# Attention: score products of several heads in one bank, and the causal mask as a product

**Trace summary.** How to read it: one execution, slowest core, us unless ns; L and a number is a source line. 1 busy time by engine, 2 the same in 40 slices (tenths; PEclk the granted TensorE clock), 3 DMA queues, 4 the chain that set the end, 5 groups by cost and what they waited for, 6 DMA issues and landing times. The chain is left out here.

```text
span 2336.8 us, 43530 instructions
## 1 busy us (share of the span) xinstructions
PE 2092.7 (90%) x12268; PEld 1464.7 (63%) x12268; DVE 1721.4 (74%) x4995; ACT 1365.5 (58%) x3316; POOL 1308.8 (56%) x1478
## 2 busy tenths in 40 slices
PE   4898999899899899899999999983399999999698
PEld 3554655555555555465556555642399999999587
DVE  3676687677678668668767767836488888888498
ACT  1265655655565565565555556563288887888454
POOL 2355464654764665666465476454577777777000
PEclk7899998999999999999889899995699999999899
DMA  6556556546565554655654556515122222222575
GB/s 176 127 135 142 118 115 149 126 106 150 127 135 128 135 122 118 156 118 116 149 123 109 140 124 146 115 39 213 26 74 74 76 75 76 74 74 69 182 243 168
DMA packets 190406, 284.46 MB, mean 122 GB/s; under 512 B 54072, under 2 KB 111056, under 8 KB 190032
## 3 DMA queue, kind: packets, MB, share of 16 engines
q1 hardware_dynamic: 168608, 236.43, 42.7%
q0 software_dynamic: 17152, 35.81, 5.0%
q10 hardware_dynamic: 4416, 9.44, 1.1%
HBM read 100.03 MB, written 37.90 MB: 59 GB/s over the span
## 5 line engine op out<-in xcount | busy, mean ns | idle before, releaser
L544 ACT ACTIVATE probs<-scores_T 128x512 f32<-128x512 f32 (+3 forms) x1536 | 654.4, 492 | 243.8 <-PE scores_T L433 240.7
L783 POOL TENSOR_SCALAR_AFFINE_SELECT probs<-probs 128x256 f32<-128x256 f32 x512 | 205.7, 410 | 522.4 <-ACT probs L544 519.4
L492 PE MATMUL ring<-k_stack,q_stack_b 96*128 96x512 f32 (+3 forms) x1024 | 396.3, 429 | 22.1 <-DVE neg_part L691 10.4
L691 DVE TENSOR_REDUCE neg_part<-ring 128x1 f32<-128x512 f32 x512 | 333.6, 685 | 97.6 <-PE ring L492 95.6
L433 PE MATMUL scores_T<-q_stack_b,k_stack 98*128 98x512 f32 (+3 forms) x1024 | 318.1, 387 | 45.4 <-ACT probs L544 44.5
L450 PE MATMUL o_ps<-probs,v_ones 128*17 128x512 f32 (+3 forms) x3072 | 341.8, 518 | 2.1 <-POOL probs L783 1.8
L492 PEld LDWEIGHTS ring<-k_stack,q_stack_b 96*128 96x128 f32 x1024 | 192.3, 196 | 227.4 <-issue 72.6
L696 DVE CUSTOM_DVE_ANT_0 ring<-ring,mask 128x384 f32<-128x384 f32 (+3 forms) x512 | 243.6, 508 | 113.5 <-PE ring L492 111.4
L696 DVE CUSTOM_DVE_ANT_0 ring<-ring,mask,neg_part 128x384 f32<-128x384 f32 (+3 forms) x512 | 260.5, 555 | 63.5 <-PE ring L492 63.3
L1107 ACT ACTIVATE o_sb<-ht_ps,ln_b,ln_g 128x128 f32<-128x128 f32 x544 | 217.9, 450 | 87.1 <-PE ht_ps L1056 86.6
L433 PEld LDWEIGHTS scores_T<-q_stack_b,k_stack 98*128 98x128 f32 x1024 | 186.3, 198 | 99.6 <-ACT probs L544 78.6
(11 more groups left out here) (190 smaller groups left out, 4552.8 us busy)
## 6 DMA issues: line engine op xcount, KB each, us to landing
u_rot<-u SPq DMA_DIRECT2D x128, 256.0 KB, 3.7
k_stack<-u_rot SPq DMA_DIRECT2D x128, 256.0 KB, 4.3
lat_w<-lat_split SPq DMA_DIRECT2D x32, 512.0 KB
q_stack_a<-u_rot SPq DMA_DIRECT2D x64, 256.0 KB
q_stack_b<-u_rot SPq DMA_DIRECT2D x64, 256.0 KB
k_stack<-u SPq DMA_DIRECT2D x64, 256.0 KB, 4.7
y<-y_rows SPq DMA_DIRECT2D x32, 512.0 KB, 6.7
x_raw<-in_xT SPq DMA_DIRECT2D x16, 512.0 KB, 5.3
```

The source lines that it names most:

```text
L492: nc.tensor.matmul(out[:, 0:k1 - k0], q_stack[qb // 4][0:3 * L, row_buf(n, qb // 4), h, P * (qb % 4):P * (qb % 4) + P], k_stack[0:3 * L, n ...
L544: nc.scalar.activation(probs[:, s % 2, h, cols], sc[(t + j) % 3][:, HALF - w:HALF], ACT.Exp).then_inc(exp_done, 1)
L691: nc.vector.tensor_reduce(neg_part[:, n % 2, part_col], src[:], AX_X, ALU.max, negate=True).then_inc(max_taken, 1)
L783: nc.gpsimd.affine_select(both, both, [[0, 2], [1, P]], ALU.is_ge, zero, base=0, channel_multiplier=-1).then_inc(kept, 1)
```

**Old kernel.**

| what | value |
|---|---|
| time, median of 3 runs | 2357.85 us (2346.51 to 2376.85) |
| profiled execution: span | 2336.8 us |
| TensorE products (PE) busy | 2092.7 us, 90% |
| weight loads (PEld) busy | 1464.7 us, 63% |
| VectorE (DVE) busy | 1721.4 us, 74% |
| ScalarE (ACT) busy | 1365.5 us, 58% |
| GpSimd (POOL) busy | 1308.8 us, 56% |
| mean granted TensorE clock | 0.939 |
| stretch 400 to 1300 us: PE, DVE, ACT busy of 900 us | 838.08, 661.91, 519.63 us |

**Reference program.**

```
att = jnp.einsum('bhql,bhkl->bhqk', q_for_k, k_lat) * L ** (-0.5)
causal = jnp.tril(jnp.ones((T, T), dtype=bool))
att = jnp.where(causal[None, None], att, -jnp.inf)
att = jax.nn.softmax(att, axis=-1)
y_lat = jnp.einsum('bhqk,bhkl->bhql', att, v_lat)
...
x = _layernorm(x + attention(x))
x = _layernorm(x + experts(x))
```

**Change tried.** The `S` items of the diagonal blocks take several heads at once: four heads where the part is 128 keys wide, two where it is 256 wide, one otherwise. Their products stand side by side in one bank. A further product, of an identity and the mask, both bf16, adds the mask to the last 128 columns of each head. VectorE takes the maxima of all heads in the bank in one reduction, without a mask. The two halves of the upper query blocks are kept apart and joined at the end of a unit. A unit has 38 `S` items.

```diff
--- before.py
+++ after.py
@@ -208,7 +208,7 @@
         k_stack = sb("k_stack", [3 * L + 2, 2, HG, T], F32R)
         v_ones = sb("v_ones", [P, 2, TB, NH, VW])
         probs = sb("probs", [P, 2, HG, 2 * HALF])
-        neg_part = sb("neg_part", [P, 2, HG * TB // 2])
+        neg_part = sb("neg_part", [P, 2, 2, HG * TB // 2])
         neg_max = sb("neg_max", [P, 2, HG * TB])
         max_hi = sb("max_hi", [HG * TB, P], F32R)
         max_lo = sb("max_lo", [HG * TB, P], F32R)
@@ -254,10 +254,13 @@
                        for j, (kb, q0, w) in enumerate(blocks)]
 
 
-        row_parts = [(h, qb, 0) for qb in range(TB) for h in range(HG)]
-        row_parts += [(h, qb, 1) for qb in range(4, TB) for h in range(HG)]
+        together = lambda qb: [(h, (4, 2, 1, 1)[qb % 4]) for h in range(0, HG, (4, 2, 1, 1)[qb % 4])]
+        row_parts = [(h, heads, qb, 0) for qb in range(4) for h, heads in together(qb)]
+        row_parts += [(h, 1, qb, 0) for qb in range(4, TB) for h in range(HG)]
+        row_parts += [(h, heads, qb, 1) for qb in range(4, TB) for h, heads in together(qb)]
+        S_TAKEN = len(row_parts) + 1
         s_place = {it: i for i, it in enumerate(row_parts)}
-        s_cost = [150 + min(HALF, P * (qb + 1) - HALF * part) for _, qb, part in row_parts]
+        s_cost = [150 + heads * min(HALF, P * (qb + 1) - HALF * part) for _, heads, qb, part in row_parts]
         s_share = [sum(s_cost[:i]) / sum(s_cost) for i in range(len(row_parts))]
         row_buf = lambda n, part: n % (2, 3)[part]
         diag_place = {(s, h): HG * i + h for i, s in enumerate(DIAG_STEPS) for h in range(HG)}
@@ -330,7 +333,7 @@
 
             kind = it[0]
             if kind == "S":
-                return max_taken, 48 * it[1] + s_place[it[2:]] + 1
+                return max_taken, S_TAKEN * it[1] + s_place[it[2:]] + 1
             if kind == "U":
                 return u_ready[it[2]], 2 * it[1] + it[3] + 1
             if kind == "WQ":
@@ -480,8 +483,8 @@
                     nc.tensor.matmul(out[:], wts["wqk"][:], u[0][:, HALF * part:HALF * part + HALF],
                                      start=True, stop=True).then_inc(ring_full, 1)
                 elif kind == "S":
-                    h, qb, part = it[2:]
-                    if (h, qb, part) == row_parts[0]:
+                    h, heads, qb, part = it[2:]
+                    if it[2:] == row_parts[0]:
                         pe.wait_ge(stacked[0][0], 48 * n + 48)
                         pe.wait_ge(stacked[1][0], 48 * n + 48)
                     if (h, qb, part) == (0, 4, 0):
@@ -489,10 +492,21 @@
                     if (h, qb, part) == (0, 4, 1):
                         pe.wait_ge(stacked[1][1], 48 * n + 48)
                     k0, k1 = HALF * part, min(HALF * part + HALF, P * (qb + 1))
-                    nc.tensor.matmul(out[:, 0:k1 - k0], q_stack[qb // 4][0:3 * L, row_buf(n, qb // 4), h, P * (qb % 4):P * (qb % 4) + P],
-                                     k_stack[0:3 * L, n % 2, h, k0:k1], start=True, stop=True).then_inc(ring_full, 1)
+                    w = k1 - k0
+                    below = qb >= 4 and part == 0
+                    for j in range(heads):
+                        last = nc.tensor.matmul(
+                            out[:, w * j:w * j + w],
+                            q_stack[qb // 4][0:3 * L, row_buf(n, qb // 4), h + j, P * (qb % 4):P * (qb % 4) + P],
+                            k_stack[0:3 * L, n % 2, h + j, k0:k1], start=j == 0, stop=below)
+                    if not below:
+                        diag = out[:, 0:heads * w].rearrange("p (h k) -> p h k", h=heads)[:, :, w - P:w]
+                        last = nc.tensor.matmul(diag, consts["mask"][:, 0:P],
+                                                consts["mask"][:, P:2 * P].unsqueeze(1).to_broadcast([P, heads, P]),
+                                                start=False, stop=True)
+                    last.then_inc(ring_full, 1)
                 elif kind == "MT":
-                    pe.wait_ge(max_taken, 48 * n + 48)
+                    pe.wait_ge(max_taken, S_TAKEN * n + S_TAKEN)
                     nc.tensor.transpose(out[0:HG * TB, 0:P], neg_max[:, n % 2, :],
                                         consts["ident"][:]).then_inc(ring_full, 1)
                 elif kind == "C":
@@ -682,21 +696,18 @@
                     nc.vector.tensor_tensor(u[1][:, cols].bitcast(F32R), u[1][:, cols], hi[1][:, cols],
                                             ALU.subtract).then_inc(k_lo_ready, 1)
                 elif kind == "S":
-                    h, qb, part = it[2:]
+                    h, heads, qb, part = it[2:]
                     w = min(HALF, P * (qb + 1) - HALF * part)
-                    col = slice(16 * (qb // 4) + 4 * h + qb % 4, 16 * (qb // 4) + 4 * h + qb % 4 + 1)
-                    part_col = slice(4 * h + qb % 4, 4 * h + qb % 4 + 1)
+                    first_col = 4 * h + qb % 4
+                    cols = slice(first_col, first_col + 4 * heads - 3, 4)
                     dve.wait_ge(ring_full, place + 1)
-                    if qb >= 4 and part == 0:
-                        nc.vector.tensor_reduce(neg_part[:, n % 2, part_col], src[:], AX_X, ALU.max,
-                                                negate=True).then_inc(max_taken, 1)
-                    else:
-                        if part == 1:
-                            dve.wait_ge(max_taken, 48 * n + s_place[h, qb, 0] + 1)
-                        nc.vector.tensor_tensor_reduce(
-                            out=src[:, 0:w], in0=src[:, 0:w], in1=consts["mask"][:, HALF - w:HALF], scale=-1.0,
-                            scalar=neg_part[:, n % 2, part_col] if part else -NEG, op0=ALU.add, op1=ALU.min,
-                            accum_out=neg_max[:, n % 2, col]).then_inc(max_taken, 1)
+                    dst = neg_max[:, n % 2, cols] if qb < 4 else neg_part[:, n % 2, part, cols]
+                    nc.vector.tensor_reduce(dst, src[:, 0:heads * w].rearrange("p (h k) -> p h k", h=heads), AX_X,
+                                            ALU.max, negate=True).then_inc(max_taken, 1)
+                    if it[2:] == row_parts[-1]:
+                        dve.wait_ge(max_taken, S_TAKEN * n + S_TAKEN - 1)
+                        nc.vector.tensor_tensor(neg_max[:, n % 2, 16:32], neg_part[:, n % 2, 0, :],
+                                                neg_part[:, n % 2, 1, :], ALU.min).then_inc(max_taken, 1)
                 elif kind == "MT":
                     dve.wait_ge(max_hi_ready, n + 1)
                     nc.vector.tensor_tensor(max_lo[:], src[0:HG * TB, 0:P], max_hi[:].bitcast(F32),
@@ -1380,7 +1391,7 @@
            "vo_lo": sb("vo_lo", [P, KC, C], F32R), "wqk": sb("wqk", [P, P]), "q_bias": sb("q_bias", [P, 1]),
            "cproj": tail["cproj"], "z_bias": tail["z_bias"], "gate": tail["gate"]}
     consts = {"cos": sb("cos", [P, T]), "sin": sb("sin", [P, T]), "ident": routes["ident"],
-              "mask": sb("mask", [P, HALF], BF16)}
+              "mask": sb("mask", [P, 2 * P], BF16)}
     xs = {"raw": sb("x_raw", [P, T]), "hi": sb("x_hi", [P, KC, T], F32R), "lo": sb("x_lo", [P, KC, T], F32R)}
     return wts, consts, xs
 
@@ -1469,7 +1480,7 @@
     same = head[:, None] == head[None, :]
     cos, sin = rope_tables()
     keep = np.arange(P)[:, None] >= np.arange(P)[None, :]
-    mask = np.concatenate([np.zeros((P, HALF - P), np.float32), np.where(keep, 0.0, NEG)], 1)
+    mask = np.concatenate([np.eye(P, dtype=np.float32), np.where(keep, 0.0, NEG)], 1)
     d = {
         "x": a["L0_attn_x"], "xT": np.ascontiguousarray(a["L0_attn_x"].transpose(0, 2, 1)),
         "w_nat": rows(a["L0_attn_c_attn_w"]),
```

**After the run.** The kernel now needs 0.84% more time.

| | before | after |
|---|---|---|
| time, median of 6 runs | 2366.76 us (2346.51 to 2376.85) | 2381.64 us (2372.76 to 2388.74) |
| ratio | 1 | 1.0084 (95% interval 1.005 to 1.0119) |
| profiled execution: span | 2336.8 us | 2371.0 us (its own time 2372.76 us) |

The change made the kernel slower by 0.8%. The ratio, with its interval, is estimated from the single runs; the quotient of the two medians would be 1.0063, and it lies in the interval too. Nearly all of the difference between the two profiles lies in the 32 units: the transposes of the maxima, one in each unit, start 31 units apart at 99.1 and 1542.6 us before (1443.5 us) and at 99.6 and 1576.7 us after (1477.1 us), which is 33.6 of the 34.2 us between the spans.

A forecast was written before the change was run, and what follows sets the result against it. TensorE was taken to bound the kernel where the change acts. Per unit, 2.8 us back from waits against 2.1 us for mask products gave -0.7 us, -22 us over 32 units: 2335 us, range 2275 to 2410 us.

The forecast's parts named there:

- TensorE bounds the kernel: In the stretch of the units TensorE is busy nine tenths in fixed order; whatever holds its next instruction holds the rest.
- VectorE's work per unit falls by 7.4 us: Maxima on VectorE: 32.4 us a unit becomes 25.0 us, as 22 plain maxima replace 32 masked ones; not itself on the path.
- TensorE gets back 2.8 us a unit, 90 us, from the waits of its weight loads on VectorE: Ring-bank waits on VectorE: some 3.2 us a unit not hidden behind products, of which 2.8 us were expected back.
- The mask products cost 2.1 us a unit, 67 us, by their columns: On TensorE, 22 added products of 4096 columns a unit: 1.8 us, about 2.1 us with a loss on narrow ones.
- The rival named: Waits on VectorE were hidden or become ScalarE and issue waits; 67 us stay, 2425 us; slower by over 2% had 0.22.

**Why the prediction was wrong.**

The main cause: the change puts 22 mask products a unit on TensorE, the engine that bounds the kernel, and that costs about 50 us of 2357 us (ratio 1.0084 with them, 0.987 without them), while all the rest of the change brings back about 30 us, where 90 us were forecast. About 32 us of the 50 come with the place where the products stand, behind the scores: with each product ahead of its scores the kernel took 2350 us instead of 2382 us. Part of these differences goes with the clock that TensorE was granted. A straight line of time against mean clock, fitted to 80 runs of the eight kernels, allows a comparison at one clock, 0.935: there the products cost 59 us, 23 of them by their place, and the rest of the change brings back 16 us.

- **TensorE bounds the kernel: right.** In the changed kernel without mask products, with VectorE's maxima cut to a sixteenth of their columns, VectorE was busy for 49% of the span instead of 71%, and the time did not fall (ratio 0.9888 against 0.987). The Trainium skill, "Trainium Kernel Development and Optimization", section "Performance Expectations", calls the busy time of products a bad metric of how close a kernel is to its limit, since they are pipelined. The traces agree: it is 90 or 91% in all eight kernels, from 2327 to 2402 us.

- **VectorE's work per unit falls by 7.4 us: wrong, it is 2.0 us** (VectorE was busy for 1721.4 us before and for 1657.1 us after, over 32 units). It was no term of the sum, but the reason to expect most of the waits back. The forecast added 0.14 us for reading the accumulator to each masked maximum. The timeline of VectorE before shows that the read starts with the next maximum, and that maxima of 128 columns, 0.35 us long, start 0.27 us apart:

```profile
832.17 0.35 DVE L696 CUSTOM_DVE_ANT_0 ring<-ring,mask,neg_part 128x128 f32<-128x128 f32 x1
832.44 0.14 DVE L696 DVE_READ_ACCUMULATOR2_ANT neg_max<- 128x1 f32 x1
832.44 0.36 DVE L696 CUSTOM_DVE_ANT_0 ring<-ring,mask,neg_part 128x128 f32<-128x128 f32 x1
832.71 0.14 DVE L696 DVE_READ_ACCUMULATOR2_ANT neg_max<- 128x1 f32 x1
```

- **TensorE gets back 2.8 us a unit, 90 us, from the waits of its weight loads on VectorE: this is the step that failed.** The changed kernel without its mask products was 1.3% faster than the kernel before (0.5 to 2.1%), about 30 us or 0.9 us a unit; at one clock it is 16 us. The forecast took 93 us of waits in 900 us, let 0.2 us of each hide behind one product, and called the rest time on the path. The waits mostly stood behind a whole block of eight `o_ps` products. In the trace before, such a block (probabilities times values) runs from 854.29 us until the next product starts at 855.06 us, and the load of that product shows a wait of 0.64 us that ends in the same moment:

```profile
855.06 0.19 PEld L492 LDWEIGHTS ring<-k_stack,q_stack_a 96*128 96x128 f32 x1 [0.64 <-DVE neg_max L696]
```

  Counted over 400 to 1300 us of that trace, such a block was running in 74 of the 93 us. A load that waited while these products ran cost nothing. When the maxima became short, in the changed kernel without mask products, the waits of score loads for VectorE fell from 83.9 to 48.5 us of these 900 us, those for which the profile shows no releaser ("issue") rose from 48.7 to 82.4 us, and the time stayed.

- **The mask products cost 2.1 us a unit, 67 us, by their columns: about right in size, wrong in kind, so the size was luck.** Measured were about 50 us, at one clock 59 us. But with 8 instead of 128 columns a head, two mask products with a score product between them started 0.35 instead of 0.36 us apart, and the kernel took 2402 us instead of 2382 us, at a lower clock. Where all the traces ran at the full clock, the products added 41.2 us with 8 columns and 45.5 us with 128, to 1218.1 us without them. What is paid is one more instruction with a weight load of its own, which in all 704 cases started only with its product. The Trainium skill, "TensorE: Matmul & The Clock Gate", section "Back-to-back issue gap", says that the spacing of products is set by both, the load and the product. The trace agrees in kind: a mask product of 8 columns takes 0.12 us there (0.35 us less the 0.23 us of a score product). Whether bf16 between float32 products adds to that wasn't tried.

- **The place of the products was not in the sum at all.** Behind the scores, the mask product comes on top of a score load that the block of `o_ps` products leaves exposed (0.82 us for one such passage, against 0.70 us without it); ahead of them its own load takes that place (0.69 us). Over 141 passages that begin behind such a block, a mask product cost 0.13 us behind its scores and 0.04 us ahead of them; in 270 others it cost 0.07 us either way.

- **The rival named, that the waits were hidden and the products stay in full, gave 2425 us.** For the waits its mechanism was the right one. It came out milder: at one clock the products cost 59 us, not 67, some 16 us do come back, and the changed kernel ran at a higher mean granted clock (0.939 against 0.928), worth about 19 us by the slope of the fitted line.

What the shared bank brings (2352 us with one head in a bank, 2327 us with several, both without mask products; 10 us at one clock) is measured, but its cause is not settled. That the short maxima changed nothing speaks against VectorE's speed, but they were not tried with one head in a bank.

**What to carry to other kernels.**

Before a wait of a weight load is counted as a gain, look what the product row shows in the same microseconds: if products run through it, as the block of eight did here in 74 of 93 us, little comes back. Work moved from an engine with room to the one that bounds has to be priced by the spacing of neighbouring instructions with their weight loads, not by columns: here 0.12 us for 8 columns and 0.13 us for 128 behind such a block. And where such a product must be, try it where a load stands exposed anyway: the place was worth 32 of 50 us as measured, and 23 of 59 us at one clock.

**What the runs showed of the hardware.**

With 8 instead of 128 columns in each mask product the mean granted clock was 0.922 instead of 0.939, and the time 2402 instead of 2382 us (where the four traces compared ran at the full clock, it was 4 us faster: 1259.3 instead of 1263.6 us). In the kernels with full mask products the mean clock was 0.939 to 0.946, in those without 0.928 to 0.936. Why it differs is not shown. A block of eight products took 0.98 us at the full level (2.4 GHz) and 1.84 us at the half (1.2 GHz), so comparisons of kernels that differ by a per cent need the clock of each run beside its time.

A weight load did not always run ahead: that of a mask product started within 0.01 us of its product in all 704 cases behind the scores, and in 638 of 704 ahead of them.
